# Residual image, scaled copy and split halves on partition 4*channel+quarter instead of 32*quarter+channel

## The chip, the cores and the metric

The kernel runs on the 8 cores of one Trainium2 chip. Each core computes 2 of the 16 images and no core talks to another. The metric is the device time of the slowest core, in microseconds; the median of three runs stands for a kernel. Each core has a matrix engine (TensorE, PE in the profile, with its weight loads as PEld), a vector engine (VectorE, DVE), a scalar engine (ScalarE, ACT), GpSimd (POOL) and SyncE (SP), which issues nearly all DMA transfers here. A transfer's work is spread over 16 DMA engines.

## The reference, cut to what matters

```python
def reference(x, w1, w2, q_w, q_dw, kv_w, kv_dw, ln_w, ln_b, proj_w, proj_b):   # x: 16 x 32 x 128 x 128
    x_ft = rfft2(group_norm(x))                          # 32 groups: each channel by itself
    top = einsum('bixy,ioxy->boxy', x_ft[:, :, :32, :32], w1)
    bot = einsum('bixy,ioxy->boxy', x_ft[:, :, -32:, :32], w2)
    x = x + irfft2(zeros_with(top, bot))                 # first residual
    g = group_norm(x)
    q = depthwise3x3(conv1x1(g, q_w), q_dw)
    k, v = split(depthwise7x7(conv1x1(g, kv_w), kv_dw))
    o = unpatch(ifft2(fft2(patch8(q)) * fft2(patch8(k))).real)   # 8 x 8 patches
    o = layer_norm_over_channels(o) * ln_w + ln_b
    return x + conv1x1(o * v, proj_w) + proj_b           # second residual
```

## The kernel before, in words

The first stage turns both images into 64 x 32 frequencies per channel with matmuls, mixes the channels per frequency (`pe_mix`, L935, weights `Wm`), and stores the result to `spectra` in DRAM. Per image, `sp_spectra` reads it back as `Y`, `pe_rows` (L700) transforms it along the rows, ScalarE copies the result to `rows_sb` (L1049), and `pe_cols` (L721) transforms it along the columns. Each of the eight results of `pe_cols` is 128 partitions by 512 pixels of a whole image: a partition holds one quarter (32 rows, `HQ`) of one channel, 4096 pixels.

That layout is the one this case is about. `x1n` is the input image in it (loaded by `sp_x`, L419); `dve_cols` adds the results of `pe_cols` to it (first residual); it is then normalised into `x1n`, split into two half-precision tiles `xh` and `xl` (high part and remainder), and scaled once more into `x1c`, to which `dve_add` adds the projected output of the second half (`pe_project`, L854). `x1c` is what `sp_body` writes to `out`, in four parts (L480).

The 1x1 convolutions (`pe_pw`, L752) want another layout: `xs`, with 32 channels on partitions 0 to 31 (`xh`), 32 to 63 (`xl`) and 64 to 95 (`xh` again), all rows in the free dimension. `sp_xs` (L434) makes it with 14 transfers for each image from the quarters of `xh` and `xl`: each takes the 32 partitions of one quarter and lays them on 32 others, in pieces of 512 B. `pe_pw` runs in two groups of channels (g = 0 and 1) of 272 matmuls each; g = 0 waits for the quarters of `xs`, g = 1 comes in the middle of `pe_body`, after six of eight units of `pe_qk` (L762, the depthwise convolutions with the patch transform; `pe_inv`, L817, is the inverse). ScalarE and VectorE copy what `pe_pw` makes into `xk`.

The order of the work is written out by hand for each engine; waits are on semaphores. SP issues in this order: loads, `spectra` stores, `Y` and `x1n` of image 0, `basis` and `T` (filter constants), `Y` of image 1, then the 14 transfers of `xs`, and for each image eight rounds of swaps between halves of `qks` (L463, L468), with the load of image 1's `x1n` after the fourth round of image 0, and the output parts at the end of each image.

Of the kernel before, what the change touches and what calls it, by code (L numbers as in the profile page):

```python
# [35 lines left out]
P = 128  # L36
# [7 lines left out]
HL = 4  # L44
# [98 lines left out]
def dft_constants():  # L143
# [58 lines left out]
    basis = np.concatenate([np.where(whole, np.rint(table), 0), np.where(whole, 0, np.sign(table))])  # L202
    tapscale = np.repeat([W16, W16 * np.sqrt(0.5)], TAPS)[:, None]

    avg4 = np.kron(np.ones((HL, HL)), np.eye(C)) / (HL * PIX)
    fold = np.kron(np.ones((2, 2)), np.eye(PP)) / C
    pair = np.kron(np.ones((2, 1)), np.eye(PP))
    f32 = np.float32
# [9 lines left out]
def build(nc, x, x_by_row, mix_w, w1x1, taps_qk, toep_v, small_w,  # L218
# [5 lines left out]
    with ctx:  # L224
# [47 lines left out]
        def sb_basis(stack, n):  # L272
# [39 lines left out]


        free = 4 * ((UNITS - 3) % RING)
        rows_sb = [qks[:, free + 2 * h:free + 2 * h + 2].rearrange("p a (q l c) -> p (a q) l c", l=HL, c=C)
                   for h in range(2)]


        o_sb = sb(ctx, "o_sb", [P, 2, C16, NP // 2])
        rows_early = [o_sb[:, 0, 8 * h:8 * h + 8].rearrange("p q (l c) -> p q l c", l=HL) for h in range(2)]  # L320

        tmp = [sb(ctx, f"tmp{i}", [P, BANK]) for i in range(2)]
        acc = tmp[0]
# [89 lines left out]
        def sp_x(sp, b, d):  # L413

            if d:
                settle(sp)
                sp.wait_ge(x1c_made, b + d)
            for hl in range(HL):
                sp.dma_start(x1n[hl * C:(hl + 1) * C, :],  # L419
                             x[b + d].rearrange("c (l r) w -> l c (r w)", l=HL)[hl]).then_inc(x1_in, 16)  # L420

        def sp_spectra(sp, i):

# [4 lines left out]
        def sp_xs(sp, b, d):  # L428


            if d:
                sp.wait_ge(pw_filled, b * (G * FILLS) + G * FILLS * d)
            def load(s, src, a, z, hl):
                sp.dma_start(xs[s * C:(s + 1) * C, a:z, PAD + hl * HQ:PAD + (hl + 1) * HQ, :],  # L434
                             src[hl * C:(hl + 1) * C, a:z, :, :]).then_inc(xs_in[hl], 16)

            first, n = HL // 2, b * 2 + 2 * d
            sp.wait_ge(xh_made, n + 1)
            for hl in range(first):
                load(0, xh, 0, PB // 2, hl)  # L440
            sp.wait_ge(xh_made, n + 2)
            for hl in range(first):
                load(0, xh, PB // 2, TILES, hl)
                load(2, xh, 0, TILES, hl)
            sp.wait_ge(xl_made, n + 2)
            for hl in range(first):
                load(1, xl, 0, TILES, hl)
            for hl in range(first, HL):
                for s, src in ((0, xh), (2, xh), (1, xl)):
                    load(s, src, 0, TILES, hl)  # L450

        def sp_body(sp, b, last):


            for u in range(UNITS):
                if u == 4 and not last:
                    sp_x(sp, b, 1)
                i = u % RING
                sp.wait_ge(qk_out, b * 16 + 2 * u + 1)
                for e in range(2):  # L460
                    own, other = 64 * e, 64 - 64 * e
                    for a, c in ((0, 32), (32, 0)):
                        sp.dma_start(KS[e][i][other + a:other + a + 32],  # L463
                                     KS[e][i][own + c:own + c + 32]).then_inc(swapped[i], 16)
                sp.wait_ge(qk_out, b * 16 + 2 * u + 2)
                for e in range(2):
                    own, other = 64 * e, 64 - 64 * e
                    sp.dma_start(QQ[e][i][other:other + 64], QQ[e][i][own:own + 64]).then_inc(swapped[i], 16)  # L468
            if not last:

                sp.wait_ge(inv_filled, b * 8 + UNITS - 2)
                sp.wait_ge(rows_out, 16)
                sp.dma_start(qks[:, free:free + 4].rearrange("p a n -> p (a n)"), rows_dram).then_inc(rows_in, 16)
                sp_xs(sp, b, 1)
            settle(sp)
            for q in range(OUT_PARTS):
                sp.wait_ge(pj_added, b * 8 + 8 // OUT_PARTS * (q + 1))
                part = slice(PIX // OUT_PARTS * q, PIX // OUT_PARTS * (q + 1))
                for hl in range(HL):
                    sp.dma_start(out[b].rearrange("c (l r) w -> l c (r w)", l=HL)[hl][:, part],  # L480
                                 x1c[hl * C:(hl + 1) * C, part]).then_inc(out_done, 16)
            if last:
                sp.wait_ge(out_done, (b + 1) * OUT_PARTS * 64)

        def load_basis(sp, n):

# [91 lines left out]
        def pool_residual(pool, n):  # L578


            if n > 1:
                pool.wait_ge(out_done, (n - 1) * OUT_PARTS * 64)
            nc.gpsimd.tensor_tensor(gst[:, 8:9], gst[:, 4:5], projb_sb[:, :], ALU.add).then_inc(res_bias, 1)
            settle(pool)
            pool.wait_ge(res_bias, n)
            pool.wait_ge(xl_made, 2 * n)
            nc.gpsimd.tensor_scalar(x1c[:, :], x1n[:, :], gst[:, 10:11], gst[:, 8:9], ALU.mult,
                                    ALU.add).then_inc(x1c_made, 1)
# [115 lines left out]
        def pe_cols(b, d, f):  # L704


            pe = nc.tensor
            if f == 0:
                if d:
                    pe.wait_ge(rows_in, 16)  # L710
                    pe.wait_ge(o_out, b * 8 + 8)
                else:
                    pe.wait_ge(bt_made, 4)
            elif f == 1:
                if d:
                    pe.wait_ge(cen, b * 4 + 4)
            else:
                pe.wait_ge(x1_added, b * 8 + 8 * d + f - 1)
            for r in range(2):
                q = 2 * f + r  # L720
                last = nc.tensor.matmul(bank[COL_BANK[f % 2]][:, r * 256:(r + 1) * 256],  # L721
                                        rows_sb[q // 8][:, q % 8].rearrange("p l o -> p (l o)"), cw_sb[:, :],
                                        start=True, stop=True)
            last.then_inc(s2_filled, 1)

# [318 lines left out]
        def act_rows(act, i, into):  # L1044

            for f in range(4):
                act.wait_ge(s1_filled, 4 * i + f + 1)
                for h in range(2):
                    last = nc.scalar.activation(  # L1049
                        into[h][:, :, :, 8 * f:8 * f + 8].rearrange("p q l o -> p o l q"),  # L1050
                        bank[ROW_BANK[f]][:, :].rearrange("p (o l h q) -> p h o l q", o=8, l=HL, h=2)[:, h], ACT.Copy)
                last.then_inc(bt_made, 1)

# [270 lines left out]
        def dve_cols(dve, b, d, f):  # L1324

            if f == 0:
                dve.wait_ge(x1_in, b * 64 + 64 * (d + 1))
            x1 = x1n[:, f * BANK:(f + 1) * BANK]
            dve.wait_ge(s2_filled, b * 8 + 8 * d + f + 1)
            nc.vector.scalar_tensor_tensor(x1, bank[COL_BANK[f % 2]][:, :], 1.0, x1, ALU.mult, ALU.add,  # L1330
                                           accum_out=bst[:, 0, f:f + 1]).then_inc(x1_added, 1)
# [291 lines left out]
```

## Time and profile before

| | |
|---|---|
| median of 3 runs | 383.45 us (382.45 to 384.54) |
| profiled execution | 383.38 us, span of its slowest core (core 3) 381.4 us |
| spans of the 8 cores | 373.1 to 381.4 us |
| PE, PEld busy | 309.5 us (81%), 226.8 us (59%) |
| DVE, ACT, POOL busy | 172.2, 174.3, 49.2 us |
| DMA | 55.48 MB, mean 145 GB/s |
| x1n<-in_x | 8 issues of 512 KB, median 9.5 us to landing |
| out_y<-x1c | 32 issues of 128 KB, median 2.2 us to landing |
| xs<-xh, xs<-xl | 28 issues, mostly of 272 KB, 5.3 to 5.7 us to landing |

The span runs from the first to the last instruction of the core; the execution's own time is 2.0 us longer than it. An engine's busy time doesn't tell what bounds the kernel: the chain of work that ended last does, followed back from the end, with the waits in it. "issue" in that chain is time in which an engine waited for nothing that the profile shows.

### The profile page before, as it was taken

How to read it: one execution, taken by the hardware profiler on the slowest of the kernel's cores; microseconds unless marked ns; L12 is line 12 of the kernel's file. 1: busy time of each engine (PE TensorE's matmuls, PEld its weight loads, DVE VectorE, ACT ScalarE, POOL GpSimd, SP SyncE). 2: the span in 40 equal slices, each digit the busy share in tenths (PEclk: the TensorE clock that was granted, in tenths of full speed). 3: DMA queues.
4: the chain of work that ended last, by engine and by line, in shares of the span. 5: the costliest groups of instructions: out<-in, count | busy, mean ns of one | idle time of the engine just before them, and what ended most of it. 6: DMA issues, size and time to landing. Idle time of an engine off the chain costs nothing.

```text
span 381.4 us, 9982 instructions; the slowest of 8 cores (373.1 to 381.4 us)
## 1 busy us (share of the span) xinstructions
PE 309.5 (81%) x4420; PEld 226.8 (59%) x4420; DVE 172.2 (45%) x309; ACT 174.3 (46%) x306; POOL 49.2 (13%) x46
## 2 busy tenths in 40 slices
PE   0989743379946997699979999985789999998985
PEld 0957533378945797655557555653576558653663
DVE  0964603032200583402437165879550349265933
ACT  1474501020222694435664526853454677524631
POOL 4000401011100054000000000815004000001500
PEclk9988865668875886568995999999959999999999
DMA  6999999821599539814890330006974541300026
GB/s 172 321 340 347 341 307 347 237 51 33 129 234 237 220 82 187 202 27 109 184 211 26 94 130 0 2 0 136 193 192 124 126 106 39 96 16 0 2 55 165
DMA packets 28219, 55.48 MB, mean 145 GB/s; under 512 B 4104, under 2 KB 18440, under 8 KB 25096
## 3 DMA queue, kind: packets, MB, share of 16 engines
q1 hardware_dynamic: 27632, 54.46, 53.1%
q8 instruction: 34, 0.56, 0.6%
q0 software_dynamic: 256, 0.26, 0.4%
q10 hardware_dynamic: 288, 0.13, 0.1%
q14 instruction: 9, 0.07, 0.1%
HBM read 33.47 MB, written 6.29 MB: 104 GB/s over the span
## 4 chain that ended last, share of the span: by engine, by line
PE 61%; issue 9%; DMA 8%; ACT 7%; SPq 5%; DVE 5%; POOL 3%; DVEq 0%; ACTq 0%; POOLq 0%
PE bank L762 23%; PE bank L935 6%; PE bank L752 5%; PE bank L660 5%; PE bank L721 4%; SPq L434 4%; PE bank L817 3%; DMA xs<-xl 3%; PE bank L854 3%; POOL xl L575 3%; PE bank L673 2%; DMA xt<-in_x_by_row 2%; ACT xh L1075 2%; PE bank L700 2%; PE bank L826 2%
## 5 line engine op out<-in xcount | busy, mean ns | idle before, releaser
L762 PE MATMUL bank<-xk,T 128*64 128x256 f32 x768 | 100.5, 417 | 2.5 <-ACT xk L1091 1.7
L762 PEld LDWEIGHTS bank<-xk,T 128*64 128x64 f32 x768 | 57.5, 144 | 45.7 <-issue 14.4
L1128 ACT ACTIVATE qks<-bank 64x512 f32<-64x512 f32 x64 | 37.8, 591 | 37.3 <-PE bank L762 36.9
L752 PE MATMUL bank<-w,xs 96*128 96x48 f16 x1088 | 38.8, 198 | 12.8 <-DMA xs<-xl 9.3
L752 PEld LDWEIGHTS bank<-w,xs 96*128 96x128 f16 x1088 | 36.8, 106 | 16.5 <-DMA xs<-xl 10.0
L1405 DVE TENSOR_TENSOR qks<-qks 128x512 f32<-128x512 f32 x32 | 20.5, 687 | 56.7 <-DMA qks<-qks 56.7
L1397 DVE COPY xk<-bank 128x480 f32<-128x480 f32 (+1 forms) x52 | 31.1, 624 | 28.2 <-PE bank L752 25.7
L1091 ACT ACTIVATE xk<-bank 128x480 f32<-128x480 f32 x60 | 32.8, 573 | 20.2 <-PE bank L752 19.7
L935 PE MATMUL bank<-Wm,bd 128*32 128x64 f32 x1024 | 24.6, 279 | 20.9 <-issue 19.4
L935 PEld LDWEIGHTS bank<-Wm,bd 128*32 128x32 f32 x1024 | 22.8, 150 | 22.6 <-issue 20.7
L596 POOL TENSOR_TENSOR o_sb<-o_sb,tmp 128x1024 f32<-128x1024 f32 x5 | 14.6, 2942 | 147.9 <-DVE tmp L1482 147.9
L660 PE MATMUL bank<-fh_sb,xt 128*128 128x128 f32 x128 | 18.8, 322 | 8.8 <-DMA xt<-in_x_by_row 8.8
L660 PEld LDWEIGHTS bank<-fh_sb,xt 128*128 128x128 f32 x128 | 18.5, 236 | 8.8 <-issue 8.8
L915 PEld LDWEIGHTS bank<-ident_sb 128*128 128x128 f32 x164 | 21.4, 212 | 3.2 <-issue 2.9
L915 PE MATMUL bank<-ident_sb 128*128 128x128 f32 x164 | 23.3, 302 | 0.0
L854 PE MATMUL bank<-tmp,small_w_sb 64*128 64x256 f32 x128 | 18.8, 417 | 4.9 <-DVE x1c L1429 4.4
L1330 DVE SCALAR_TENSOR_TENSOR x1n<-bank,x1n 128x512 f32<-128x512 f32 x16 | 11.0, 690 | 25.0 <-PE bank L721 25.0
L1322 DVE COPY ys<-bank 128x512 f32<-128x512 f32 x4 | 2.8, 692 | 37.4 <-PE bank L935 37.4
L1165 ACT ACTIVATE tmp<-bank 128x512 f32<-128x512 f32 x16 | 9.3, 596 | 22.3 <-PE bank L839 22.3
L721 PE MATMUL bank<-tables_sb,qks 128*128 128x256 f32 x64 | 18.6, 444 | 1.1 <-ACT qks L1049 1.1
L700 PE MATMUL bank<-tables_sb,Y 128*32 128x64 f32 x512 | 13.1, 281 | 7.8 <-issue 5.2
L1109 ACT ACTIVATE o_sb<-o_sb,small_w_sb 128x256 f32<-128x256 f32 x28 | 14.5, 588 | 7.1 <-DVE o_sb L1455 5.7
(107 smaller groups left out, 366.8 us busy)
## 6 DMA issues: line engine op xcount, KB each, us to landing
Wm<-in_mix_w SPq DMA_DIRECT2D x16, 1024.0 KB, 25.9
xt<-in_x_by_row SPq DMA_DIRECT2D x8, 512.0 KB, 11.1
x1n<-in_x SPq DMA_DIRECT2D x8, 512.0 KB, 9.5
qks<-qks SPq DMA_DIRECT2D x64, 64.0 KB, 2.0
qks<-qks SPq DMA_DIRECT2D x32, 128.0 KB, 2.3
out_y<-x1c SPq DMA_DIRECT2D x32, 128.0 KB, 2.2
xs<-xh SPq DMA_DIRECT2D x12, 272.0 KB, 5.7
basis<-in_basis SPq DMA_DIRECT2D x4, 784.0 KB
```

Source lines behind the costliest of these rows:

```text
L660: last = nc.tensor.matmul(bank[f % 4][:, c * P:(c + 1) * P], xt[i][:, 4 * f + c, :], fh_sb[:, :], start=True, stop=True)
L700: last = nc.tensor.matmul(bank[ROW_BANK[f]][32 * s:32 * s + 32, o * 64:(o + 1) * 64], Y[:, :, 8 * f + o], eh_sb[:, s * 64:(s + 1) * 64], s ...
L721: last = nc.tensor.matmul(bank[COL_BANK[f % 2]][:, r * 256:(r + 1) * 256], rows_sb[q // 8][:, q % 8].rearrange("p l o -> p (l o)"), cw_sb[ ...
L752: last = nc.tensor.matmul(bank[PW_BANK[r % 4]][:, k * GC:(k + 1) * GC], xs[:, p, PS * rb:PS * rb + WR, :].rearrange("k r c -> k (r c)"), w ...
L762: last = nc.tensor.matmul(bank[to][64 * e:64 * e + 64, i * NP:(i + 1) * NP], T[:, g * GC + ch, t, :], xk[:, ch, :, t:t + PB].rearrange("p ...
L854: last = nc.tensor.matmul(bank[PJ_BANK[jc % 2][s]][:, 0:NP], projw_sb[half, e * P:(e + 1) * P], tmp[jc % 2][half, :].rearrange("p (j e n) ...
L915: nc.tensor.matmul(bank[to][:, 0:P], ident_sb[:, :], ident_sb[:, :], start=True, stop=True)
L935: last = nc.tensor.matmul(bank[m % 4][32 * g:32 * g + 2 * MIX, k * 2 * C:(k + 1) * 2 * C], bd[n % 2][:, K8 * g + k, part, 2 * qp:2 * qp + ...
L1091: nc.scalar.activation(o, i, ACT.Copy).then_inc(pw_act, 1)
L1128: last = nc.scalar.activation(dst[e][u % RING][64 * e:64 * e + 64], bank[4 + ty][64 * e:64 * e + 64, :], ACT.Copy)
L1397: nc.vector.tensor_copy(o, i).then_inc(pw_dve, 1)
L1405: last = nc.vector.tensor_tensor(KS[e][u % RING], QQ[e][u % RING], KS[e][u % RING], ALU.mult)
```

## The change

Partition p of `x1n`, `x1c`, `xh` and `xl` now holds channel p // 4, quarter p % 4, where it held quarter p // 32, channel p % 32. In that order the 128 partitions are consecutive runs of 16 KB of the image in DRAM, so that the load of an image and each part of the output is one transfer over 128 partitions in place of four over 32. The source of an `xs` transfer is now every fourth partition in place of 32 consecutive ones. The constants that know the layout (the averaging matrix `avg4`, the projection weights and its bias) and the views of `rows_sb` are permuted to match; their shapes stay. The waits count 16 for a transfer in place of 64 for four.

```diff
-    avg4 = np.kron(np.ones((HL, HL)), np.eye(C)) / (HL * PIX)
+    avg4 = np.kron(np.eye(C), np.ones((HL, HL))) / (HL * PIX)
...
-        rows_sb = [qks[:, free + 2 * h:free + 2 * h + 2].rearrange("p a (q l c) -> p (a q) l c", l=HL, c=C)
+        rows_sb = [qks[:, free + 2 * h:free + 2 * h + 2].rearrange("p a (q c l) -> p (a q) c l", l=HL, c=C)
...
-            for hl in range(HL):
-                sp.dma_start(x1n[hl * C:(hl + 1) * C, :],
-                             x[b + d].rearrange("c (l r) w -> l c (r w)", l=HL)[hl]).then_inc(x1_in, 16)
+            sp.dma_start(x1n[:, :], x[b + d].rearrange("c (l r) w -> (c l) (r w)", l=HL)).then_inc(x1_in, 16)
...
             def load(s, src, a, z, hl):
                 sp.dma_start(xs[s * C:(s + 1) * C, a:z, PAD + hl * HQ:PAD + (hl + 1) * HQ, :],
-                             src[hl * C:(hl + 1) * C, a:z, :, :]).then_inc(xs_in[hl], 16)
+                             src[hl:P:HL, a:z, :, :]).then_inc(xs_in[hl], 16)
...
-                for hl in range(HL):
-                    sp.dma_start(out[b].rearrange("c (l r) w -> l c (r w)", l=HL)[hl][:, part],
-                                 x1c[hl * C:(hl + 1) * C, part]).then_inc(out_done, 16)
+                sp.dma_start(out[b].rearrange("c (l r) w -> (c l) (r w)", l=HL)[:, part],
+                             x1c[:, part]).then_inc(out_done, 16)
...
-                                        rows_sb[q // 8][:, q % 8].rearrange("p l o -> p (l o)"), cw_sb[:, :],
+                                        rows_sb[q // 8][:, q % 8].rearrange("p o l -> p (o l)"), cw_sb[:, :],
...
-                        into[h][:, :, :, 8 * f:8 * f + 8].rearrange("p q l o -> p o l q"),
+                        into[h][:, :, 8 * f:8 * f + 8, :].rearrange("p q o l -> p o l q"),
...
-                dve.wait_ge(x1_in, b * 64 + 64 * (d + 1))
+                dve.wait_ge(x1_in, b * 16 + 16 * (d + 1))
...
-    projw = np.zeros((2, C16, HL, 2, HL, C), pw.dtype)
+    projw = np.zeros((2, C16, HL, 2, C, HL), pw.dtype)
     for hl in range(HL):
-        projw[:, :, hl, :, hl] = pw.transpose(1, 0, 2)
+        projw[:, :, hl, :, :, hl] = pw.transpose(1, 0, 2)
```

On SP's queue, the load of image 1's `x1n` stands between the fourth and the fifth round of swaps of image 0 (a row is source line, transfer, destination and source, partitions x elements, and how many alike). Before:

```order
L463 DMA qks<-qks 32x512 x4
L468 DMA qks<-qks 64x512 x2
L419 DMA x1n<-in_x 32x4096 x4
L463 DMA qks<-qks 32x512 x4
L468 DMA qks<-qks 64x512 x2
```

With the change:

```order
L461 DMA qks<-qks 32x512 x4
L466 DMA qks<-qks 64x512 x2
L418 DMA x1n<-in_x 128x4096
L461 DMA qks<-qks 32x512 x4
L466 DMA qks<-qks 64x512 x2
```

Nothing changed its place; four issues of 32 partitions became one of 128, so the swaps behind it are issued three issues sooner. At the end of image 1, and of the program, SP's queue before:

```order
L463 DMA qks<-qks 32x512 x4
L468 DMA qks<-qks 64x512 x2
L463 DMA qks<-qks 32x512 x4
L468 DMA qks<-qks 64x512 x2
L480 DMA out_y<-x1c 32x1024 x16
L224 UNCONDITIONAL_BRANCH
```

With the change:

```order
L461 DMA qks<-qks 32x512 x4
L466 DMA qks<-qks 64x512 x2
L461 DMA qks<-qks 32x512 x4
L466 DMA qks<-qks 64x512 x2
L477 DMA out_y<-x1c 128x1024 x4
L224 UNCONDITIONAL_BRANCH
```

The sixteen issues of the output became four, each behind a wait of its own for two of the eight additions. The orders on PE, DVE, ACT and POOL hold the same instructions with the same shapes.

## Rows read from the trace of the kernel before

All rows are of core 3, the slowest core of the profiled execution; times count from the start of its span.

**Rows 1.** Chain that ended last, mixing stage: start us, us, what.

```profile
48.15 4.93 issue
53.08 3.64 PE bank L935 x128
...
77.52 6.55 PE bank L935 x255
```

**Rows 2.** Busy time by stretch: stretch, us, engines' busy us (instructions), PEclk, DMA share, GB/s.

```profile
48.00:53.00 5.00, 0.15 (x8) 0.00 (x0) 0.42 (x2) 0.00 (x0) 0.00 (x0) 0.75 0.96 328
77.00:94.00 17.00, 15.64 (x549) 14.74 (x553) 5.01 (x17) 2.60 (x5) 2.04 (x4) 0.71 0.17 39
```

**Rows 3.** PE in order of time, image 0, around the convolutions of group 1.

```profile
192.57 1.17 PE L752 MATMUL bank<-w,xs 96*128 96x48 f16 x40
194.16 3.07 PE L752 MATMUL bank<-w,xs 96*128 96x48 f16 x102 [0.42 <-ACT xk L1091]
199.60 5.38 PE L752 MATMUL bank<-w,xs 96*128 96x48 f16 x130 [2.37 <-issue]
205.57 5.51 PE L762 MATMUL bank<-xk,T 128*64 128x256 f32 x32 [0.58 <-ACT xk L1091]
```

**Rows 4.** PE in order of time, image 1, the same place in its program.

```profile
312.19 1.17 PE L752 MATMUL bank<-w,xs 96*128 96x48 f16 x40
313.78 7.07 PE L752 MATMUL bank<-w,xs 96*128 96x48 f16 x232 [0.42 <-ACT xk L1091]
321.40 3.96 PE L762 MATMUL bank<-xk,T 128*64 128x256 f32 x32 [0.55 <-ACT xk L1091]
```

**Rows 5.** Busy time by stretch at these two places; columns as in rows 2.

```profile
200.00:202.00 2.00, 2.00 (x55) 2.00 (x53) 1.32 (x2) 1.40 (x3) 0.00 (x0) 0.50 0.57 147
316.00:320.00 4.00, 3.96 (x138) 3.71 (x134) 3.43 (x7) 3.94 (x8) 0.00 (x0) 1.00 0.17 42
```

**Rows 6.** DMA queues, 193 to 196.6 us: all packets; then queue, packets, MB, share.

```profile
DMA packets 67, 0.68 MB, mean 190 GB/s; under 512 B 20, under 2 KB 20, under 8 KB 26
...
q1 hardware_dynamic: 67, 0.68, 93.0%
```

**Rows 7.** DMA queues, 196.6 to 199.6 us.

```profile
q8 instruction: 1, 0.02, 2.8%
```

**Rows 8.** DMA rates: x1n's load, T's load, then rows_dram's store; columns as in rows 2.

```profile
186.50:197.50 11.00, 10.32 (x188) 6.94 (x184) 6.21 (x10) 8.64 (x17) 0.00 (x0) 1.00 1.00 213
...
124.00:128.00 4.00, 4.00 (x17) 2.88 (x15) 2.80 (x8) 2.21 (x8) 0.00 (x0) 0.81 0.91 381
...
157.50:159.50 2.00, 0.69 (x17) 0.69 (x18) 0.13 (x1) 0.07 (x1) 0.00 (x0) 0.50 1.02 412
```

**Rows 9.** SP's DMA queue in order of time, the load of x1n for image 1.

```profile
185.79 1.90 SPq L419 DMA_DIRECT2D x1n<-in_x  x4
```

**Rows 10.** Chain that ended last, rows and columns of image 0; then columns of image 1.

```profile
111.64 5.16 issue
...
120.38 10.06 PE bank L721 x32
...
238.02 1.92 PE bank L721 x8
```

**Rows 11.** ScalarE's copies into rows_sb: ns min/median/max, first and last start us.

```profile
L1049 ACT ACTIVATE qks<-bank x8: 597/620/643, 109.1 to 119.7; 128x256 f32<-128x256 f32 x8
```

**Rows 12.** Chain that ended last, the last xs transfer of image 0.

```profile
153.00 5.77 DMA xs<-xl
```

**Rows 13.** DMA rate while xs of image 0 is filled; columns as in rows 2.

```profile
144.00:158.00 14.00, 9.07 (x192) 8.59 (x190) 5.26 (x8) 6.07 (x12) 3.76 (x1) 0.58 1.01 193
```

**Rows 14.** SP's DMA queue in order of time, the last output part.

```profile
377.49 1.70 SPq L480 DMA_DIRECT2D out_y<-x1c  x4
```

**Rows 15.** DMA rate under the last output part; columns as in rows 2.

```profile
378.50:379.00 0.50, 0.00 (x0) 0.00 (x0) 0.00 (x0) 0.00 (x0) 0.00 (x0) 1.00 1.00 229
...
380.50:381.00 0.50, 0.00 (x0) 0.00 (x0) 0.00 (x0) 0.00 (x0) 0.00 (x0) 0.50 0.01 0
```

More of the change, by code:

```diff
@@ L314, in build @@
         free = 4 * ((UNITS - 3) % RING)
-        rows_sb = [qks[:, free + 2 * h:free + 2 * h + 2].rearrange("p a (q l c) -> p (a q) l c", l=HL, c=C)
+        rows_sb = [qks[:, free + 2 * h:free + 2 * h + 2].rearrange("p a (q c l) -> p (a q) c l", l=HL, c=C)
                    for h in range(2)]
         o_sb = sb(ctx, "o_sb", [P, 2, C16, NP // 2])
-        rows_early = [o_sb[:, 0, 8 * h:8 * h + 8].rearrange("p q (l c) -> p q l c", l=HL) for h in range(2)]
+        rows_early = [o_sb[:, 0, 8 * h:8 * h + 8].rearrange("p q (c l) -> p q c l", l=HL) for h in range(2)]
         tmp = [sb(ctx, f"tmp{i}", [P, BANK]) for i in range(2)]
@@ L478, in sp_body @@
                 part = slice(PIX // OUT_PARTS * q, PIX // OUT_PARTS * (q + 1))
-                for hl in range(HL):
-                    sp.dma_start(out[b].rearrange("c (l r) w -> l c (r w)", l=HL)[hl][:, part],
-                                 x1c[hl * C:(hl + 1) * C, part]).then_inc(out_done, 16)
+                sp.dma_start(out[b].rearrange("c (l r) w -> (c l) (r w)", l=HL)[:, part],
+                             x1c[:, part]).then_inc(out_done, 16)
             if last:
-                sp.wait_ge(out_done, (b + 1) * OUT_PARTS * 64)
+                sp.wait_ge(out_done, (b + 1) * OUT_PARTS * 16)
         def load_basis(sp, n):
@@ L581, in pool_residual @@
             if n > 1:
-                pool.wait_ge(out_done, (n - 1) * OUT_PARTS * 64)
+                pool.wait_ge(out_done, (n - 1) * OUT_PARTS * 16)
             nc.gpsimd.tensor_tensor(gst[:, 8:9], gst[:, 4:5], projb_sb[:, :], ALU.add).then_inc(res_bias, 1)
@@ L1607 @@
         "small_w": np.concatenate([lnw, lnb, projw.reshape(P, 2 * P), np.tile(
-            np.asarray(L1_conv_proj_b).reshape(1, C), (HL, 1)).reshape(P, 1)], 1),
+            np.asarray(L1_conv_proj_b).reshape(C, 1), (1, HL)).reshape(P, 1)], 1),
     }
```

## Prediction, made before the changed kernel ran

> **What bounds the kernel now.** I read the chain that ended last first. It runs mostly through PE's matmuls, with two kinds of gap that DMA causes. The first is the filling of `xs`, once for each image: the chain follows SP's transfers until the last lands [rows 12]. The second is "issue", PE waiting for nothing that the profile shows. Three such places matter: the mixing stage, with gaps of 4.9 us [rows 1]; the row transform of image 0, 5.16 us [rows 10]; and the middle of the group-1 convolutions of image 0, 2.37 us [rows 3].
>
> What is PE waiting for there? In the mixing stage a stretch between gaps holds 128 matmuls [rows 1], each with its weight load. Where DMA was busy 0.96 of the time at 328 GB/s, PE did next to nothing for 5 us; where DMA was busy 0.17, the same matmuls ran 255 in a row [rows 1, 2]. A separate DMA queue, the profile's "instruction", moves code in pieces of about 16 KB: one in [rows 7]. I read this as blocks of code, 128 matmul and weight-load pairs each, that come late when the DMA engines are loaded.
>
> The gap in image 0's convolutions fits. PE did 40 + 102 = 142 pairs of the group, stood still, and did the other 130 [rows 3]. A block of 128 that ended there began 14 pairs into the group, at about 193.0 (192.57 plus 14/40 of 1.17). From 193 to 196.6 all 67 packets are of q1, the ordinary transfers, and the code piece shows only in 196.6 to 199.6 [rows 6, 7]. What fills the engines is image 1's `x1n`, issued at 185.79 [rows 9]: the stretch 186.5 to 197.5 is full (share 1.00) and yet moves only 213 GB/s [rows 8]. Behind the gap PE's granted clock is 0.50, the 1.2 GHz level, where it was 1.00 (2.4 GHz) at the same place in image 1 [rows 5].
>
> Image 1 is what this place costs without a load of `x1n`: 272 pairs with no gap but 0.42 us for ScalarE [rows 4]. From the first pair to the end of the next 32 matmuls of L762 it is 325.36 - 312.19 = 13.17 us there, and 211.08 - 192.57 = 18.51 us in image 0 [rows 3, 4]. The difference, **5.3 us**, is gap and lower clock together.
>
> **The change part by part.** *The load of x1n over 128 partitions.* It is 2.10 MB. At 213 GB/s that takes 9.8 us; `T`, an equally large load that goes over 128 partitions, went through in a stretch at 381 GB/s, and a store from 128 partitions at 412 [rows 8]. I take 381, the nearest row (same direction, same 16 KB per partition): 5.5 us. The load then ends at about 192.0 in place of 197.5, before the code block is wanted at 193.0. The swaps of two rounds queue behind it, as the order shows; in [rows 5] such a remainder went on at 147 GB/s and 0.57 busy, and no gap followed. So the block comes in the 4.3 us that are left before PE runs dry (193.0 to 197.24), the gap closes and the clock stays up: -5.3 us. If the load is no faster than 213 GB/s, nothing is gained; if a gap of 1 us is left, about 4. The swaps' own earlier arrival is worth nothing: the chain there is PE's [rows 3].
>
> The Trainium skill (SBUF — State Buffer, Door 1: The DMA port swizzle) says that 32 partitions reach 8 of 16 ports and 128 reach all. The trace agrees in size: 213 against 381 GB/s. By that page's ceiling of about 218 GB/s for 8 ports the load before would be 9.6 us, the same as by the row.
>
> *The load for image 0.* It is also shortened by 4.3 us, in the row transform with its 5.16 us gap. Here `basis` and `T` are queued right behind, and [rows 8] show `T` still moving at 124 us. The engines stay loaded through the gap, and the mixing stage shows gaps as long at 328 GB/s [rows 1, 2]. I take 0, with up to the whole 4.3 us as the other end. A loss is excluded only as far as the same bytes in less time can't hold the block longer.
>
> *The output parts.* Before, four issues take 1.70 us [rows 14], the engines then run near 229 GB/s and are idle from 380.5 [rows 15]. The part is 0.524 MB: 2.3 us at 229, 1.27 us at the 412 of the 128-partition store [rows 8]. From issue to idle are 3.0 us, so 0.7 lie before the traffic; 0.7 + 1.3 = 2.0 puts the end 1.0 us sooner. Ends: 0 (the rate stays) and 1.3 (the first issue alone decides). I take -1.0. The other parts lie under PE's projection, and image 0's under the next image; they cost nothing either way, as long as SP comes to the next swap in time.
>
> *The strided source of xs.* Same 14 transfers, same pieces of 512 B, same 32 destination partitions. The trace holds no transfer from every fourth partition. The stretch of 14 us moves 193 GB/s at share 1.01 [rows 13]. Upper end: the writes still go to 32 partitions, and the nearest such load made 213 [rows 8], a tenth better, 1.3 us for each image. Lower end: reads that hop from partition to partition cost as much, a tenth, 1.4 us. Between them I take 0.
>
> The same section of the Trainium skill would give the source all 16 ports now; the destination keeps 8, so by it too the ceiling is that of the writes, and the sum stays.
>
> *Copies, matmuls, constants.* The shapes are unchanged. ScalarE's eight copies into `rows_sb` (620 ns) [rows 11] write with the same innermost step; only the last two precede the columns, so even a tenth more is 0.1 us. Zero.
>
> **Sum.** 383.4 (the profiled execution) - 5.3 - 1.0 + 0 + 0 = **377.1**. Its own time is within 0.1 of the median of the runs, 383.45, so I carry nothing over.
>
> **The rivals.**
>
> *The gap stays (0.16).* Code may be late for another reason than the load's length: the swaps behind `x1n` come at once and fill the engines again, and the mixing stage shows that traffic at 328 GB/s, the full width, delays as much. For: [rows 1, 2]. Against: the piece came only after the load's stretch ended [rows 6 to 8]. Then only the output gains: 383.4 - 1.0 = 382.4.
>
> *The gap of the row transform closes too (0.18).* If the code waits just for what stands ahead of it on its engine, a load that ends 4.3 us sooner frees it 4.3 us sooner: the gap falls to 0.9 us, and the columns behind it, 10.06 us for 32 matmuls against 4 x 1.92 = 7.68 in image 1 [rows 10], run at the higher clock. -4.3 - 2.4 more: 370.4; half of it 373.7. Against: `basis` and `T` follow at once.
>
> The Trainium skill (DMA: Bandwidth & Descriptors, Queues, rings and completion order) lets each engine go round its queues and change after a whole packet. By that rule the code would wait for one packet at most, so this rival would hold and the mixing gaps would be short; the 4.9 us there speak against it.
>
> *xs becomes slower than before (0.07).* Reads that hop over the partitions could hold back each piece of 512 B. From about 29% on (8.2 us in both images, of 14 us each) it eats the 6.3 us and 1.9 more and the kernel is slower by over 0.5%. A third slower is 2 x 4.7 = 9.4: 386.5. For: the stretch is already saturated, nothing hides it, and PE waits for its end [rows 12]. Against: bytes, pieces and destinations are the same.
>
> **How the numbers follow.** Forecast 0.59, the rivals 0.16, 0.18, 0.07. About 0.5% (1.9 us) is what a measurement of this kernel can tell from no change: under 381.5 is faster, over 385.4 slower. Faster: the forecast and the second rival, less the tail of the forecast with a slower `xs`: 0.76. Same: the first rival and that tail: 0.17. Slower: 0.07. The forecast alone spans 374.5 (`xs` gains 2.6) to 380.9 (`xs` loses 2.8, no gain at the end). The range takes in the first rival and half of the second: 372 to 382.9; outside lie the third and the far end of the second, some 0.15.
>
> **What would show it.** Right: image 1's `x1n` as one transfer of about 5.5 us near 380 GB/s; no "issue" gap and PEclk 1.00 through image 0's group 1, about 13.2 us from first pair to the end of L762's 32; the engines idle some 2.0 us after the last issue; the gap in the row transform still near 5 us; the `xs` stretches at 14 us and 193 GB/s. Wrong: a code piece still landing over 6 us after 193, a load near 213 GB/s in spite of its 128 partitions, or an `xs` stretch a quarter longer.

## The result: 3.6% slower, through the filling of xs

| | before | after |
|---|---|---|
| median of 4 runs | 383.44 us (382.45 to 384.54) | 397.1 us (396.82 to 398.78) |
| profiled execution, its span (core 3 in both) | 383.38, 381.4 us | 397.02, 395.0 us |
| DMA | 55.48 MB, 145 GB/s | 55.48 MB, 140 GB/s |

The ratio is 1.0363, 95% interval 1.0337 to 1.0388. The forecast was 377.1. Line numbers are 1 to 3 lower than before: `xs` L432, `pe_pw` L749, `pe_qk` L759, `x1n` L418, output L477.

Where the time went is read by laying the two chains side by side, at places that both have:

| place in the chain, core 3 | before, us | after, us | change since the row above |
|---|---|---|---|
| image 0: first `xl` transfer issued | 143.82 | 140.12 | -3.7 |
| PE starts on the last of `xs` | 158.81 | 165.87 | **+10.8** |
| the 32 matmuls behind group 1 start | 205.57 | 209.31 | -3.3 |
| image 1: first `xl` transfer issued | 264.81 | 268.61 | +0.1 |
| PE starts on the last of `xs` | 279.31 | 292.86 | **+9.7** |
| last addition of the output starts | 376.71 | 391.13 | +0.9 |
| end of the span | 381.4 | 395.0 | -0.8 |

The chain that ended last, after (start us, us, what); the first row answers to the gap in [rows 10], the others to [rows 12]:

```profile
108.72 3.75 issue
...
151.47 14.35 DMA xs<-xl
165.87 3.79 PE bank L749 x90
...
278.25 14.57 DMA xs<-xl
292.86 2.82 PE bank L749 x66
```

The last `xs` transfer of image 0 holds the chain for 14.35 us, where it was 5.77. The page's table of DMA issues (KB each, median us from issue to landing) has the transfers from `xh`, of both images, at 12.6 us where it had 5.7:

```profile
xs<-xh SPq DMA_DIRECT2D x12, 272.0 KB, 12.6
```

Busy time by stretch while `xs` is filled, image 0 and then image 1 (columns as in [rows 2]); it answers to [rows 13], 193 GB/s at share 1.01:

```profile
140.00:149.00 9.00, 1.77 (x14) 1.56 (x12) 0.00 (x0) 0.99 (x3) 3.99 (x3) 0.67 1.24 115
149.00:157.00 8.00, 4.76 (x110) 4.50 (x110) 3.29 (x5) 3.43 (x6) 0.00 (x0) 0.50 1.24 112
...
270.00:279.00 9.00, 8.65 (x120) 6.08 (x118) 4.02 (x9) 3.12 (x6) 0.00 (x0) 0.74 1.25 110
```

The rate fell to 110 to 115 GB/s, while the share of the DMA engines rose to 1.24 and 1.25. A share is the packets' own time over that of 16 engines; above 1, packets of one engine overlap. So the same 512 B pieces are each under way for longer; the engines don't wait for work. From 142 to 157 us 3363 packets take 1.232 of the 16 engines' time, 88 ns each; before, from 145 to 157 us, 4387 take 1.029 of it, 45 ns each.

The other three places, PE in order of time in image 0's group 1 first, which answers to [rows 3]:

```profile
198.97 1.17 PE L749 MATMUL bank<-w,xs 96*128 96x48 f16 x40
200.56 6.91 PE L749 MATMUL bank<-w,xs 96*128 96x48 f16 x230 [0.42 <-ACT xk L1088]
208.70 0.22 PE L749 MATMUL bank<-w,xs 96*128 96x48 f16 x2 [1.23 <-DVE xk L1394]
209.31 5.50 PE L759 MATMUL bank<-xk,T 128*64 128x256 f32 x32 [0.40 <-issue]
```

On this core the gap of 2.37 us behind pair 142 is gone. From the first pair to the end of the 32 matmuls it is 214.81 - 198.97 = 15.84 us, where it was 18.51 and 13.17 was forecast. Of the missing 2.67 us, 1.54 are the 32 matmuls (5.50 for 3.96) and 1.13 lie ahead of them, where the last two pairs start 1.23 us late. The row puts that down to VectorE's copies, but the chain has the last of these ending at 207.92 and PE standing still for 0.77 us more:

```profile
205.51 2.41 DVE xk L1394 x4
207.92 0.77 issue
```

These two pairs come behind pair 142 + 128 = 270, where by the prediction's blocks of 128 a new one begins. A code piece moves from 206.0 to 207.2, and PE goes on 1.5 us behind its end; before, the piece of [rows 7] ended at 198.0 and PE went on 1.6 us behind it. By this timing the wait is the late code again, one block further on; no run tries it apart.

The other cores show how far the gap behind pair 142 closed: it was 1.96 to 2.64 us on the eight cores before and is 0 to 1.99 now, 1.50 on core 0, whose span is nearly the longest, and 1.99 on core 4. It goes with the start of the code piece, counted from the first pair: 3.8 to 4.6 us before; now no gap where it starts at 1.7 or 1.8, gaps of 0.2 to 0.8 at 2.3 to 2.8, and 1.50 and 1.99 at 3.5 and 3.9.

The granted clock of core 3, busy time by stretch, against [rows 5]:

```profile
200.00:202.00 2.00, 1.58 (x57) 1.43 (x54) 1.70 (x4) 1.95 (x5) 0.00 (x0) 1.00 0.87 312
210.00:212.00 2.00, 2.00 (x13) 1.31 (x12) 2.00 (x4) 0.00 (x0) 0.00 (x0) 0.50 0.04 8
```

The clock is at 1.00 (2.4 GHz) through the convolutions and falls to 0.50 (1.2 GHz) only behind the stop ahead of the last two pairs. The DMA issues of 191 to 193 us and the queues of 191 to 201 us, against [rows 6, 7]:

```profile
x1n<-in_x SPq DMA_DIRECT2D x1, 2048.0 KB, 13.1
...
q1 hardware_dynamic: 344, 2.06, 73.3%
q8 instruction: 1, 0.02, 0.6%
```

Image 1's load is now one issue, but it takes 13.1 us to land. The rate in the same view is 0 from 193.5 to 194.75, so the load begins to move some 2.6 us after its issue at 192.19, and the swaps, issued from 193.04 on, move at the same time. And the last output part, DMA rate by half microseconds, against [rows 15]:

```profile
392.50:393.00 0.50, 0.00 (x0) 0.00 (x0) 0.00 (x0) 0.00 (x0) 0.00 (x0) 1.00 0.57 229
393.00:393.50 0.50, 0.00 (x0) 0.00 (x0) 0.00 (x0) 0.00 (x0) 0.00 (x0) 1.00 0.98 401
393.50:394.00 0.50, 0.00 (x0) 0.00 (x0) 0.00 (x0) 0.00 (x0) 0.00 (x0) 1.00 0.96 393
394.00:394.50 0.50, 0.00 (x0) 0.00 (x0) 0.00 (x0) 0.00 (x0) 0.00 (x0) 0.64 0.08 25
```

It moves near 400 GB/s, as forecast, for about 1.3 us.

### The profile page after: what moved, and what is told of

Read it like the earlier page. It is cut to its first block, busy times and chain, and to the rows that moved or that the text cites. A ratio compares the mean times of both kernels' runs of the same rounds, so it can differ in the third digit from the quotient of the medians.

```text
span 395.0 us, 9952 instructions; the slowest of 8 cores (388.4 to 395.0 us)
## 1 busy us (share of the span) xinstructions
PE 309.7 (78%) x4420; PEld 227.2 (58%) x4420; DVE 172.3 (44%) x309; ACT 174.5 (44%) x306; POOL 49.2 (12%) x46
## 2 busy tenths in 40 slices
DMA packets 27739, 55.48 MB, mean 140 GB/s; under 512 B 3624, under 2 KB 17960, under 8 KB 24616
## 4 chain that ended last, share of the span: by engine, by line
PE 56%; DMA 12%; issue 9%; ACT 7%; SPq 7%; DVE 6%; POOL 3%; DVEq 0%; ACTq 0%; POOLq 0%
PE bank L759 21%; DMA xs<-xl 7%; PE bank L932 6%; SPq L432 5%; PE bank L718 4%; PE bank L657 4%; PE bank L749 4%; PE bank L814 3%; PE bank L851 3%; POOL xl L572 3%; PE bank L670 2%; ACT xh L1072 2%; DMA xt<-in_x_by_row 2%; PE bank L697 2%; PE bank L823 2%
## 5 line engine op out<-in xcount | busy, mean ns | idle before, releaser
L759 PE MATMUL bank<-xk,T 128*64 128x256 f32 x768 | 100.2, 415 | 2.3 <-ACT xk L1088 1.1
L759 PEld LDWEIGHTS bank<-xk,T 128*64 128x64 f32 x768 | 58.7, 143 | 44.0 <-issue 13.6
L749 PE MATMUL bank<-w,xs 96*128 96x48 f16 x1088 | 38.5, 196 | 29.1 <-DMA xs<-xl 26.4
L749 PEld LDWEIGHTS bank<-w,xs 96*128 96x128 f16 x1088 | 36.0, 105 | 33.3 <-DMA xs<-xl 27.4
L1402 DVE TENSOR_TENSOR qks<-qks 128x512 f32<-128x512 f32 x32 | 20.5, 687 | 57.0 <-DMA qks<-qks 57.0
L932 PE MATMUL bank<-Wm,bd 128*32 128x64 f32 x1024 | 23.4, 271 | 19.9 <-issue 18.4
L932 PEld LDWEIGHTS bank<-Wm,bd 128*32 128x32 f32 x1024 | 21.8, 145 | 21.4 <-issue 19.4
L851 PE MATMUL bank<-tmp,small_w_sb 64*128 64x256 f32 x128 | 20.7, 450 | 4.9 <-DVE x1c L1426 4.4
L657 PE MATMUL bank<-fh_sb,xt 128*128 128x128 f32 x128 | 17.8, 310 | 8.6 <-DMA xt<-in_x_by_row 8.6
L657 PEld LDWEIGHTS bank<-fh_sb,xt 128*128 128x128 f32 x128 | 17.5, 225 | 8.6 <-issue 8.6
L697 PE MATMUL bank<-tables_sb,Y 128*32 128x64 f32 x512 | 13.1, 282 | 7.0 <-issue 3.8
L1426 DVE TENSOR_TENSOR x1c<-bank,x1c 128x256 f32<-128x256 f32 x32 | 11.9, 418 | 15.2 <-PE bank L851 15.0
## 6 DMA issues: line engine op xcount, KB each, us to landing
Wm<-in_mix_w SPq DMA_DIRECT2D x16, 1024.0 KB, 25.7
xs<-xh SPq DMA_DIRECT2D x12, 272.0 KB, 12.6
```

Source lines behind the costliest of these rows:

```text
L657: last = nc.tensor.matmul(bank[f % 4][:, c * P:(c + 1) * P], xt[i][:, 4 * f + c, :], fh_sb[:, :], start=True, stop=True)
L697: last = nc.tensor.matmul(bank[ROW_BANK[f]][32 * s:32 * s + 32, o * 64:(o + 1) * 64], Y[:, :, 8 * f + o], eh_sb[:, s * 64:(s + 1) * 64], s ...
L749: last = nc.tensor.matmul(bank[PW_BANK[r % 4]][:, k * GC:(k + 1) * GC], xs[:, p, PS * rb:PS * rb + WR, :].rearrange("k r c -> k (r c)"), w ...
L759: last = nc.tensor.matmul(bank[to][64 * e:64 * e + 64, i * NP:(i + 1) * NP], T[:, g * GC + ch, t, :], xk[:, ch, :, t:t + PB].rearrange("p ...
L851: last = nc.tensor.matmul(bank[PJ_BANK[jc % 2][s]][:, 0:NP], projw_sb[half, e * P:(e + 1) * P], tmp[jc % 2][half, :].rearrange("p (j e n) ...
L932: last = nc.tensor.matmul(bank[m % 4][32 * g:32 * g + 2 * MIX, k * 2 * C:(k + 1) * 2 * C], bd[n % 2][:, K8 * g + k, part, 2 * qp:2 * qp + ...
```

## The experiments

The first question is whether the strided source of `xs` is all of the loss, and the wide transfers all of the gain. Three kernels answer it; five more ask what makes such a transfer slow, and what to do about it.

**The change without the strided source.**

```diff
-                             src[hl:P:HL, a:z, :, :]).then_inc(xs_in[hl], 16)
+                             src[hl * C:(hl + 1) * C, a:z, :, :]).then_inc(xs_in[hl], 16)
```

> The changed kernel, with the source of every xs transfer put back to 32 neighbouring partitions (xs then holds the wrong partitions of xh and xl; the amount of work is the same). Stride theory (the loss is the source that takes every fourth partition): the xs stretches of both images fall from 25.7 and 24.2 us back to about 15, DMA near 190 GB/s in them in place of 110, and the time falls by some 20 us, to 375 to 378. Rival (the loss comes from the one wide transfer of x1n or of the outputs colliding with xs): the xs stretches stay over 20 us and the time over 390.

Measured: 377.05 us, ratio to before 0.9798 (0.9738 to 0.9857). The chain, image 0 and image 1:

```profile
147.32 6.48 DMA xs<-xl
...
265.70 5.79 DMA xs<-xl
```

With 32 neighbouring partitions as the source, the last transfers are back at 6.48 and 5.79 us. In group 1 of image 0 (core 4) PE goes from 189.61 to 203.14, 13.53 us, 13.17 in image 1 before. So the loss is the stride's, and what is left of the change gains 2.0%.

**The kernel before with only the strided source.**

```diff
-                             src[hl * C:(hl + 1) * C, a:z, :, :]).then_inc(xs_in[hl], 16)
+                             src[hl:P:HL, a:z, :, :]).then_inc(xs_in[hl], 16)
```

> The kernel before, with nothing but the source of the xs transfers changed to every fourth partition (xs then holds the wrong partitions). Stride theory: the xs stretches grow from 15 to 24 to 26 us, at about 110 GB/s, and the time rises by about 20 us, to 401 to 406, above the changed kernel, since the gains of the wide load and output are not in it. Rival (the wide transfers are the loss): the time stays at 383 to 385.

Measured: 403.8 us, ratio 1.0522 (1.0453 to 1.0591). The chain:

```profile
153.94 13.64 DMA xs<-xl
...
283.47 15.08 DMA xs<-xl
```

The stride alone costs 5.2%, about 20 us, nearly the 10.8 + 9.7 of the table. The two parts, -2.0 and +5.2, add up to +3.2%; within their intervals that is the +3.6 of the whole change.

**The wide load alone.** The order of before; x lies in DRAM by quarters, so that the load of `x1n` over 128 partitions needs no new layout on the chip.

```diff
-            for hl in range(HL):
-                sp.dma_start(x1n[hl * C:(hl + 1) * C, :],
-                             x[b + d].rearrange("c (l r) w -> l c (r w)", l=HL)[hl]).then_inc(x1_in, 16)
+            sp.dma_start(x1n[:, :], x[b + d].rearrange("l c n -> (l c) n")).then_inc(x1_in, 16)
...
-        "x": np.asarray(x),
+        "x": np.asarray(x).reshape(BATCH, C, HL, PIX).transpose(0, 2, 1, 3),
```

> The kernel before, with its own partition order and its own xs and output transfers; only x1n is loaded by one transfer over 128 partitions, from an image that lies in DRAM in that order. It shows what the wide load alone is worth. Code-block theory (the prediction's): no gap in image 0's group-1 convolutions, 2.4 us; if the granted clock stays at 1.00 there as well, 5.3 in all; with the row transform's gap some 1.4 us shorter, as in the changed kernel: 376 to 380. Rival (the gap there closed for another reason, the later xs): the gap stays, 382 to 384.

Measured: 377.89 us, ratio 0.9846 (0.979 to 0.9902), so -5.9 us (-8.1 to -3.8) where the first term of the sum said -5.3. PE in order of time (core 1), against [rows 3, 4]:

```profile
192.93 1.17 PE L750 MATMUL bank<-w,xs 96*128 96x48 f16 x40
194.52 7.07 PE L750 MATMUL bank<-w,xs 96*128 96x48 f16 x232 [0.42 <-ACT xk L1089]
202.14 3.97 PE L760 MATMUL bank<-xk,T 128*64 128x256 f32 x32 [0.55 <-ACT xk L1089]
```

It is 206.11 - 192.93 = 13.18 us, image 1's own value. Over the eight cores it is 13.0 to 15.8 us, where it was 17.7 to 18.9 before; one core keeps a gap of 0.67, and core 6 one of 1.82. DMA queues, 184 to 194 us and then 194 to 196 us:

```profile
q1 hardware_dynamic: 328, 2.26, 75.5%
...
q1 hardware_dynamic: 258, 0.51, 87.1%
q8 instruction: 1, 0.02, 3.5%
```

The code piece again shows only late in the load, which was issued at 184.92 and lands 11.5 us after; but that is now 1 to 3 us behind the first pair, where it was 4 to 7 us in [rows 7]. That is soon enough: PE would have run dry some 4.7 us behind it (192.57 to 197.23 before). Part of the lead isn't the width's: on this core the load is issued 8.0 us ahead of the first pair, where it was 6.8, since groups of 32 matmuls of L760 ahead of it took up to 4.38 us for 3.9, at a granted clock of 0.81. Of the two cores with the old distance one has no gap, and the other is core 6.

**Each xs transfer by itself.** The change, with a wait ahead of each issue for the landing of the one before.

```diff
+        flight, landed = [], [0] * HL
...
+                if flight:
+                    sp.wait_ge(xs_in[flight[0]], 16 * landed[flight[0]])
+                flight[:] = [hl]
+                landed[hl] += 1
```

> The changed kernel, with SP waiting for each xs transfer to land before it issues the next. Depth theory (a strided transfer alone is fast, it is several in flight at once that slow each other): while one moves, the rate is 200 GB/s or more, as in the first transfers of the changed kernel, and each of 272 KB takes 1.3 to 1.5 us of traffic and 3 to 3.5 us in all; the stretch of 14 is 40 to 48 us and the time 420 to 445. Read theory (hopping over partitions is slow by itself): about 110 GB/s also alone, 2.5 us of traffic and 4.5 us in all, the time 450 or more.

Measured: 445.18 us (451.15 in a second run). DMA rate in one such transfer of 272 KB (core 2), microsecond by microsecond:

```profile
172.50:173.50 1.00, 0.00 (x0) 0.00 (x0) 0.00 (x0) 0.00 (x0) 0.00 (x0) 0.50 0.96 203
173.50:174.50 1.00, 0.00 (x0) 0.00 (x0) 0.00 (x0) 0.00 (x0) 0.00 (x0) 0.50 0.92 76
```

It fits neither theory whole. A transfer alone starts at 203 GB/s and then drops to 76; it ends within that second microsecond, but the engines are busy for 0.92 of it. So a hopping piece isn't slow by itself from the start, and a lone transfer isn't quick to its end either. The kernel is much slower because each transfer now waits out the landing of the last, some 4.4 us apart.

**Groups of transfers by themselves.** The change, and behind its last output nine groups of eight transfers of 272 KB, each group after the last one has landed. A block is 32 neighbouring partitions, a fourth is every fourth of 128, a second every second of 64; 0 and 1 are DRAM.

```diff
...
+            for n, (src, dst) in enumerate(((block, block), (fourth, block), (block, fourth), (fourth, fourth),
+                                            (second, block), (fourth, 0), (block, 1), (0, block), (1, fourth))):
+                for i in range(8):
+                    s, hl = i // 4, i % 4
+                    to = scratch[dst, i, :, :, 0] if dst in (0, 1) else into[dst[s], hl:5 * TILES:5]
+                    at = scratch[src, i, :, :, 0] if src in (0, 1) else pieces[src[hl], 0:TILES]
+                    sp.dma_start(to, at).then_inc(measured, 16)
+                sp.wait_ge(measured, 128 * (n + 1))
```

> The changed kernel, and behind its last output nine groups of 8 transfers each with nothing else running: 32 partitions, 17 pieces of 512 B in each, 272 KB a transfer, SP waiting for each group to land. Source and destination by group: (1) 32 neighbouring partitions to 32 neighbouring ones, (2) every fourth to neighbouring, (3) neighbouring to every fourth, (4) every fourth to every fourth of the same groups of four, (5) every second partition of a half to neighbouring, (6) every fourth to DRAM, (7) neighbouring to DRAM, (8) DRAM to neighbouring, (9) DRAM to every fourth. Crossing theory (a strided source is slow only where source and destination partitions are spread unlike each other): 1 near 190 GB/s, 2 near 110, 3 near 110, 4 at 250 or more, 6 to 9 none below 150. Read theory (hopping over the source's partitions is slow by itself): 2, 4 and 6 near 110, 1, 3, 7, 8 and 9 not.

Measured, one stretch for each group in this order (core 5; the last figure is GB/s):

```profile
397.00:408.40 11.40, 0.00 (x0) 0.00 (x0) 0.00 (x0) 0.00 (x0) 0.00 (x0) 0.52 0.94 196
410.30:427.10 16.80, 0.00 (x0) 0.00 (x0) 0.00 (x0) 0.00 (x0) 0.00 (x0) 0.50 1.20 133
429.60:442.30 12.70, 0.00 (x0) 0.00 (x0) 0.00 (x0) 0.00 (x0) 0.00 (x0) 0.50 0.83 175
443.70:451.70 8.00, 0.00 (x0) 0.00 (x0) 0.00 (x0) 0.00 (x0) 0.00 (x0) 0.50 1.00 279
453.20:469.90 16.70, 0.00 (x0) 0.00 (x0) 0.00 (x0) 0.00 (x0) 0.00 (x0) 0.50 1.17 133
472.20:480.30 8.10, 0.00 (x0) 0.00 (x0) 0.00 (x0) 0.00 (x0) 0.00 (x0) 0.50 0.97 275
481.70:492.20 10.50, 0.00 (x0) 0.00 (x0) 0.00 (x0) 0.00 (x0) 0.00 (x0) 0.50 0.89 212
493.80:504.90 11.10, 0.00 (x0) 0.00 (x0) 0.00 (x0) 0.00 (x0) 0.00 (x0) 0.50 1.12 201
507.00:516.00 9.00, 0.00 (x0) 0.00 (x0) 0.00 (x0) 0.00 (x0) 0.00 (x0) 0.50 0.85 248
```

Reading every fourth partition is not slow: into DRAM it is the second quickest of all, 275 GB/s, and into the same fourths 279. Writing a block isn't either: 201 from DRAM, 196 from a block. Only the two together are, at 133 GB/s and a share of 1.2, the same signs as in the kernel; every second partition is enough. The reverse, block to fourth, is 175, so the loss isn't the same both ways. The theory that reading is slow falls; so does the figure of 110 that was expected for groups 2 and 3, which came out above it. This is one execution; its other seven cores agree with these figures for groups 2 and 4 within 2%.

**xs on the same fourths.** If the combination is slow and fourth to fourth is the quickest, `xs` should lie on every fourth partition too. Here row s of channel c is on partition 4c + s; the unused fourth row gets zeros once, and the weights are laid out to match.

```diff
-        xs = sb(ctx, "xs", [3 * C, TILES, XR, PS], F16)
+        xs = sb(ctx, "xs", [P, TILES, XR, PS], F16)
...
-                sp.dma_start(xs[s * C:(s + 1) * C, a:z, PAD + hl * HQ:PAD + (hl + 1) * HQ, :],
+                sp.dma_start(xs[s:P:HL, a:z, PAD + hl * HQ:PAD + (hl + 1) * HQ, :],
...
+            sp.dma_start(xs[HL - 1:P:HL, :, PAD:PAD + H, :], zeros).then_inc(zeros_in, 16)
...
```

> The changed kernel with xs laid out to match: partition 4*channel+s (s: xh, xl, xh again; the fourth holds zeros, loaded once, with zero weights), the 1x1 weights in the same order, so that every xs transfer goes from every fourth partition to every fourth of the same groups of four. It computes the reference. Crossing theory: these transfers run at 250 GB/s or more, the xs stretches from the first xl transfer to the last landing fall from 25.7 and 24.2 us to 8 to 11, less than the 15 of the kernel before, and the time to 362 to 372. Read theory: the stretches stay over 22 us and the time over 392.

Measured: 368.14 us, ratio to before 0.958 (0.9447 to 0.9713). The chain (core 7), image 0:

```profile
146.10 5.09 DMA xs<-xl
151.24 0.77 PE bank L751 x24
```

From the first `xl` issue at 139.94 to PE's start are 11.3 us, against 15.0 before and 25.7 with the change. In image 1 the chain no longer goes through `xs` at all. This is the quickest of the kernels here, some 9 us under the forecast. Its cores also have a higher mean granted clock, 0.92 to 0.94, than those of the kernel before, 0.85 to 0.89 in its profiled execution, so not all of the 4.2% is the transfers' own time.

**Which pairs of groups.** Nine more groups in the same way: block to the same block, to the next, to the one 64 partitions away; fourth to the next fourth; second to the same second; fourth to second; two with 16 partitions; fourth to block with one transfer in flight.

```diff
...
+            for src, dst, away, one in ((block, block, 0, 0), (block, block, 1, 0), (block, block, 2, 0),
+                                        (fourth, fourth, 1, 0), (second, second, 0, 0), (fourth, second, 0, 0),
+                                        (low, low, 0, 0), (low, high, 0, 0), (fourth, block, 0, 1)):
```

> The changed kernel, and behind its last output nine more groups of 8 transfers each with nothing else running, 17 pieces of 512 B in each partition, SP waiting for each group to land. By group: neighbouring partitions to neighbouring ones, (1) to the same block of 32, (2) to the next block, (3) to the block 64 partitions away; (4) every fourth to every fourth, one partition on; (5) every second of a half to the same; (6) every fourth to every second of a half; 16 partitions, every fourth of the lower half, (7) to the same partitions and (8) to the same of the upper half; (9) every fourth to neighbouring, each landing before the next is issued. Match theory (a transfer is slow where an engine's share of it reads and writes at different places, fast where both are spread alike): 1 to 3 alike and near 195 GB/s, 4 near 280, 5 near 195, 6 at 140 or less, 7 and 8 alike. Spread theory (a transfer is as fast as its destination is spread over the partitions): 6 like 5, and 4 above both. A lone transfer of 9 ends at about 150 while it moves, as in the run with one in flight.

Measured (core 3): groups 1, 2, 4, 5, 6, then the first transfer of 9.

```profile
393.90:405.50 11.60, 0.00 (x0) 0.00 (x0) 0.00 (x0) 0.00 (x0) 0.00 (x0) 0.52 0.88 192
407.30:417.90 10.60, 0.00 (x0) 0.00 (x0) 0.00 (x0) 0.00 (x0) 0.00 (x0) 0.50 0.90 210
...
431.90:440.00 8.10, 0.00 (x0) 0.00 (x0) 0.00 (x0) 0.00 (x0) 0.00 (x0) 0.50 0.96 275
441.40:452.90 11.50, 0.00 (x0) 0.00 (x0) 0.00 (x0) 0.00 (x0) 0.00 (x0) 0.50 0.90 194
454.60:470.80 16.20, 0.00 (x0) 0.00 (x0) 0.00 (x0) 0.00 (x0) 0.00 (x0) 0.50 1.20 138
...
490.20:491.90 1.70, 0.00 (x0) 0.00 (x0) 0.00 (x0) 0.00 (x0) 0.00 (x0) 0.50 0.85 164
```

What decides is the spacing on both sides: over 32 partitions equal spacing gives 192 to 279 GB/s wherever the groups lie, and fourth to second is as slow as fourth to block, although each of the two is quick with its own kind. The two groups of 16 partitions, 145 and 174 GB/s, differ more than the theory of equal spacing lets them; it says nothing of why.

**What in a queue makes it slow.** Nine groups of five transfers, with the blocks, the number in flight and the size of a piece varied.

```diff
...
+            for src, dst, frm, to, pair, wide in (
+                    (fourth, block, turn, turn, 0, 0), (fourth, block, turn, same, 0, 0), (fourth, block, same, turn, 0, 0),
+                    (fourth, block, turn, (0, 2, 1, 3, 0), 0, 0), (fourth, block, turn, turn, 1, 0),
+                    (block, block, turn, same, 0, 0), (block, second, turn, turn, 0, 0),
+                    (fourth, block, turn, turn, 0, 1), (block, block, turn, turn, 0, 1)):
```

> The changed kernel, with nine groups of transfers behind its last output; each group begins when the one before has landed, and its five transfers are in flight together, unless said otherwise. A transfer moves 17 pieces of 512 B from each of 32 partitions (272 KB). Groups: (1) every fourth partition to a block of 32, sources and blocks in turn; (2) the same, but all five into one block; (3) all five from one set of every fourth partition, into blocks in turn; (4) as 1, but the blocks in the order 0, 2, 1, 3, 0; (5) as 1, but only two in flight at once; (6) block to block, all five into one block; (7) block to every second partition; (8) as 1 with 16 pieces of 1 KB in place of 17 of 512 B; (9) block to block in turn, with 16 pieces of 1 KB. Theory of the piece (a piece that comes from hopping partitions and lands in a block is slow by itself): 1 to 5 all near 135 GB/s, 8 clearly better than 135 if the cost is one for each piece and near 135 if it goes by bytes. Theory of company (the crossing only costs when several such transfers overlap, as the single ones moved at 175 against 139 in a queue): 5 between 135 and 175, nearer 165; 1 and 4 near 135. Theory of the destinations (transfers into different blocks get in each other's way): 2 back near 195, 3 near 135. Its contrary (crowding into one block): 2 at 110 or below while 6 stays near 195. Group 7: near 178, as block to every fourth was.

Measured (core 5): groups 1 and 2, the first two transfers of 5, groups 6, 8 and 9.

```profile
394.60:404.90 10.30, 0.00 (x0) 0.00 (x0) 0.00 (x0) 0.00 (x0) 0.00 (x0) 0.50 1.18 135
407.40:417.80 10.40, 0.00 (x0) 0.00 (x0) 0.00 (x0) 0.00 (x0) 0.00 (x0) 0.50 1.17 134
...
445.90:449.70 3.80, 0.00 (x0) 0.00 (x0) 0.00 (x0) 0.00 (x0) 0.00 (x0) 0.50 1.09 147
...
462.80:470.00 7.20, 0.00 (x0) 0.00 (x0) 0.00 (x0) 0.00 (x0) 0.00 (x0) 0.50 0.88 193
...
482.00:503.50 21.50, 0.00 (x0) 0.00 (x0) 0.00 (x0) 0.00 (x0) 0.00 (x0) 0.50 1.10 122
506.10:521.20 15.10, 0.00 (x0) 0.00 (x0) 0.00 (x0) 0.00 (x0) 0.00 (x0) 0.50 0.84 174
```

Both theories of the destinations fall: one block for all five, or blocks in turn, is the same 134 to 135 GB/s, and so are groups 3 and 4. Group 7, block to every second, makes 172, near the 178 that was expected. Pieces of 1 KB don't help (122), so the cost goes by bytes. Two in flight make 147 and one alone 164 to 174, less of a recovery than the theory of company wants. Five transfers took 10.3 us and two 3.8: that is 6.5 / 3 = 2.17 us for each further one of 278.5 KB, or 128 GB/s, behind a first that takes 1.6 (the fifth of that group, alone, at 174 GB/s). Lone and paired transfers thus look better because a quick start is a larger part of them, as in the run with one in flight.

## Why the prediction was wrong

- **The step that failed** is "*The strided source of xs*": "Upper end ... a tenth better", "Lower end: reads that hop from partition to partition cost as much, a tenth", "Between them I take 0". It measured +10.8 and +9.7 us on the chain, and about 20 us by itself in the kernel of before: a filling that is two thirds longer, not a tenth. The lower end had no row behind it; it was the upper one mirrored. What it left out is that the rate hangs on source and destination together: the same writes make 196 GB/s from a block and 133 from every fourth partition.
- The third rival named the place, the missing cover, and the point from which it decides (29% longer), but its price, a third longer and 386.5 us, was too small, and "bytes, pieces and destinations are the same" was taken as evidence against it. Its picture, reads that hold back each piece, was wrong too: reads from every fourth partition make 275 GB/s into DRAM.
- **The load of `x1n`**, -5.3: the mechanism, code that comes late under the load, held, but not on every core. In the changed kernel core 3 kept -2.7 of the gain; over the cores the place takes 13.2 to 18.3 us, where it took 17.7 to 18.9, so the first rival, a gap that stays behind the swaps, is nearly right for cores 0 and 4. By itself the load is worth -5.9 (-8.1 to -3.8), but that holds a shorter gap of the row transform as well, so its nearness to -5.3 is in part luck. The step inside it, a load of 5.5 us that ends before the code is wanted, missed: it lands 11.5 to 13.1 us after its issue, swaps in between, and the code piece still comes late in it, often soon enough.
- **The output parts**, -1.0: -0.8 on the last one, at the rate that was forecast.
- **The gap of the row transform**, taken as 0 with 4.3 as the other end, is a second term that missed: 5.16 us before, 3.75 after. Over the eight cores it is 4.96 to 6.12 before and 4.76 to 5.72 with only the stride, but 2.75 to 4.50 after and 2.43 to 3.90 with only the wide load, a gain of about 2 us and less than the second rival's. On core 3 it begins 2.9 us sooner after the change (108.72 against 111.64); over the cores it begins at 106.0 to 111.6 before and at 106.3 to 111.2 after, so these 2.9 us are the spread of the cores and not the change.
- **The sum**: without the stride the kernel is at 377.05, where the forecast was 377.1. That is partly luck: the kernel of before, run beside it, stood at 384.83, so the gain is 7.8 us and not 6.3, and the row transform's 2 us, which the sum had at 0, are in it. Against these the one term taken at 0 between two mirrored tenths cost 20.5 us, three times what the rest was to gain.

The Trainium skill (SBUF — State Buffer, Door 1: The DMA port swizzle) lets the ports that a side reaches set the ceiling, about 218 GB/s for 8 of them; the prediction took from it that the writes to 32 partitions remain the limit. Block to block, 192 to 210 GB/s, agrees. Fourth to block writes the same partitions and makes 133 to 135, so here the measurement decides: the ports of the destination alone don't give the rate.

What stays open is why unlike spacing is slow: the runs show that the cost goes by bytes, comes after a quick start and doesn't depend on which blocks; they show no engine's or port's own traffic in these groups. The Trainium skill (DMA: Bandwidth & Descriptors, Back-pressure in remote DMA) tells of transfers between cores that a full destination port stalls the way back to the engines; no run here shows whether something like it happens within one core. Why block to fourth keeps 175 is open as well, and so is what sets the time at which the code piece comes.

## What to carry to other kernels

A layout that makes one transfer wide can change the spacing of partitions in another: price every transfer that touches the tile, and first the one whose end PE waits for. Where no row shows a new kind of transfer, give its price a bound that a row supports, or leave the range wide; the mirrored tenth here hid a factor of 1.7. And keep the spacing of source and destination alike: the same wide layout gained 4.2% once `xs` lay on the same fourths.

## What the chip showed that I had not expected

Copies within SBUF of the same bytes, in the same pieces, ranged from 133 to 279 GB/s by the spacing of partitions alone: fourth to fourth 279, block to block 196, block to fourth 175, fourth or second to block 133. Fourth to block, moved alone, starts at over 200 GB/s and falls within a microsecond. In the saturated queue of the kernel it made 110 to 115.
